# High and low parts of the routing weights in one weight block: two logit products per chunk instead of three, and one more add on VectorE

## Chip, cores and metric

The kernel runs on one NeuronCore of a Trainium2 chip. The metric is the device time of one launch in microseconds (us). The engines are TensorE (PE; its weight loads are shown apart as PEld), VectorE (DVE), ScalarE (ACT), GpSimd (POOL) and SyncE (SP, which only issues transfers here).

## What is computed

Two residual blocks act on x, 8 sequences of 128 tokens with 512 features. In block 0 a language-biased LoRA layer with 8 experts ("cond0") feeds a second LoRA layer whose 15 routing logits choose among 8 experts ("ffn0"). In block 1 a paged attention with 32 query heads and 8 key heads feeds a third LoRA layer ("ffn1"), whose gate is a small network of 32 hidden units. All is float32. The pieces that matter here are the three sets of routing logits:

```python
# cond0: 8 logits per token, with a bias of 5 for the sequence's language, top 2 of 8
logits = jnp.einsum('btd,ed->bte', x, Wr) + bias[:, None, :]
topw, topi = jax.lax.top_k(logits, TOP_K)
...
# ffn0: 15 logits per token, softmax, the 8 largest kept
logits = jnp.einsum('btd,nd->btn', x, router_W) + router_b
probs = jax.nn.softmax(logits, axis=-1)
topk_p, topk_i = jax.lax.top_k(probs, E)
...
# ffn1: 32 hidden units, layer norm, relu, then 8 logits, top 2
h = xf @ gw1.T + gb1
mu = jnp.mean(h, axis=-1, keepdims=True)
var = jnp.mean((h - mu) ** 2, axis=-1, keepdims=True)
h = jax.nn.relu((h - mu) * jax.lax.rsqrt(var + LN_EPS) * ln_gamma + ln_beta)
gates = h @ gw2.T + gb2
```

## The kernel before, in words

The program has three stages, one after the other, each a block in which every engine has its own list of instructions, with a barrier between them: `first_block` (cond0 and ffn0), `attention` (64 steps, 8 key heads by 8 sequences), `last_layer` (ffn1).

**Products in three parts.** Float32 accuracy comes from splitting each operand into a high part, rounded to the fp32r type, and a low part, the rest. ScalarE writes the high parts, VectorE (for some weights GpSimd) the low parts. A product is then three matmuls in one sum: high by high, high by low, low by high. `mm3` (line 285) issues them; its lines 287, 288 and 289 are the rows named L287, L288 and L289 in the profile, in all stages.

**A LoRA layer on TensorE.** The 1024 tokens are two halves of 512, which is the width of one matmul. The 512 features are four chunks of 128, which are summed. `hidden(h)` makes the 128 expert activations of a half (12 matmuls), `logits(h)` the routing logits with one row for each logit (8, 15 or 32 rows; 12 matmuls), `base(h, o)` one of four blocks of outputs (12 matmuls). `turn_logits` (line 320, its row is L325) turns the logits so that the tokens lie on the partitions, with eight transposes. `turn_gates` (L341) turns the gates back, and `experts` adds the LoRA part.

**Where the logits go.** ScalarE copies the two rows of logits from PSUM into `wk.hg` (`layer_logits_scalar`, L419), TensorE turns them into bank 7 of PSUM, and VectorE reads them from there: L622 in cond0, L639 in ffn0, L1303 in ffn1. From there a chain of small VectorE operations, each linked to the one before through a semaphore, makes the gates: `top2_gates` (L429 to L447) in cond0 and ffn1, L641 to L658 in ffn0. It ends with `widen_gates` (L457), for which `turn_gates` waits. In ffn1 the chain has a detour: the 32 hidden units (`ghid`) go through the layer norm, L1304 to L1316, with the root taken on GpSimd (L1257), back to TensorE for `gate_turn` (L1350) and `gate_out` (L1356), and only then through `top2_gates`; `count` (L1363) counts tokens per expert and waits for that.

**Orders written out by hand.** `layer_tensor` (line 353), used for cond0 and ffn0, issues hidden(0), logits(0), logits(1), hidden(1), turn_logits, base(0, 0), base(0, 1), base(0, 2), turn_gates(0), base(0, 3), then the experts. `last_layer` issues for ffn1: 32 transposes of the attention's output (L1344), then it waits for the low parts of four blocks and issues logits(0), waits for the low parts of all eight blocks (L1292, semaphore `blk_lo`) and issues logits(1), hidden(0), turn_logits, hidden(1), base(0, 0), gate_turn, base(0, 1), gate_out, base(0, 2), base(0, 3), count.

**What else is in these queues.** In cond0 ScalarE computes sines of rotary angles (L212, L213) ahead of its copies of the logits; VectorE makes the angles. In ffn0 VectorE has the rotary tables (L237) ahead of L639; two of its four buffers have to be stored by SP first. In ffn1 GpSimd adds x1's high and low parts into x (L1259, 128 by 4096 elements) once sixteen loads that SP issues at the stage's start have landed.

Of the kernel before, what the change touches and what calls it, by code (L numbers as in the profile page):

```python
# [31 lines left out]
P = 128  # L32
# [208 lines left out]
class Layer:  # L241


    def __init__(self, sb, name, routes, placed=None):

        self.name, self.routes = name, routes
        self.route_w = sb(name + "_route_w", [P, CT, routes])
        self.route_hi, self.route_lo = (sb(name + n, [P, CT, routes], F32R) for n in ("_route_hi", "_route_lo"))
        if placed:
            w, b = slice(0, LW), slice(LW, LW + DM)  # L250
            self.w_hi, self.w_lo = (part[:, w].rearrange("p (c n) -> p c n", c=CT) for part in placed)
            self.b_hi, self.b_lo = (part[:, b] for part in placed)
            return
        self.w_hi, self.w_lo = sb(name + "_w_hi", [P, CT, DM + P], F32R), sb(name + "_w_lo", [P, CT, DM + P], F32R)
        self.b_hi, self.b_lo = sb(name + "_b_hi", [P, DM], F32R), sb(name + "_b_lo", [P, DM], F32R)
# [40 lines left out]
class LayerTensor:  # L296
# [14 lines left out]
    def logits(self, h):  # L311

        L = self.L
        self.pe.wait_ge(self.wk.route_lo_done, self.k + 1)
        for c in range(CT):
            ins = mm3(self.pe, self.ps[0:L.routes, 7 - h, :], (L.route_hi[:, c, :], L.route_lo[:, c, :]),
                      (self.x_hi[h][:, c, :], self.x_lo[h][:, c, :]), c == 0, c == CT - 1)
        ins.then_inc(self.wk.logits_wide, 1)

    def turn_logits(self):  # L320

        n = self.L.routes
        self.pe.wait_ge(self.wk.logits_copied, 2 * self.k + 2)
        for b in range(SEQS):
            ins = self.pe.transpose(self.ps[:, 7, b * n:b * n + n], self.wk.hg[0:n, b // 4, (b % 4) * P:(b % 4) * P + P], self.ident[0:n, 0:n])  # L325
        ins.then_inc(self.wk.logits_done, 1)
# [85 lines left out]

def layer_logits_scalar(act, k, ps, L, wk):
# [3 lines left out]
    for h in range(2):  # L417
        act.wait_ge(wk.logits_wide, 2 * k + h + 1)
        act.activation(wk.hg[0:L.routes, h, :], ps[0:L.routes, 7 - h, :], ACT.Copy).then_inc(wk.logits_copied, 1)  # L419
# [41 lines left out]
def first_block(nc, t, ps, cst, ones, prob, ahead, x1_split, rope_tab, mask_tab):  # L461
    ident, iota = cst[:, C_ID:C_ID + P], cst[:, C_IOTA:C_IOTA + EXP]
    with ExitStack() as ctx:
# [84 lines left out]
        def _(act):  # L548
# [3 lines left out]
            for h in range(2):  # L552
# [3 lines left out]
                if h == 0:  # L556
                    act.activation(L[0].b_hi[:, :], raw_b[:, :], ACT.Copy).then_inc(w_hi_done, 1)
                    act.wait_ge(route_in, 32)
                    for k in range(2):
                        act.activation(L[k].route_hi[:, :, :], L[k].route_w[:, :, :], ACT.Copy).then_inc(wk.route_hi_done, 1)  # L560
# [24 lines left out]
        def _(dve):  # L585
# [13 lines left out]
            for h in range(2):  # L599
# [4 lines left out]
                if h == 0:  # L604
                    dve.wait_ge(w_hi_done, CT + 1)
                    dve.tensor_tensor(L[0].b_lo[:, :], raw_b[:, :], L[0].b_hi[:, :].bitcast(F32), ALU.subtract).then_inc(wk.split_w, 1)
                    for k in range(2):
                        dve.wait_ge(wk.route_hi_done, k + 1)
                        dve.tensor_tensor(L[k].route_lo[:, :, :], L[k].route_w[:, :, :], L[k].route_hi[:, :, :].bitcast(F32),
# [12 lines left out]
            link(dve.scalar_tensor_tensor(out=lg0[:, :, :], in0=bias0[:, :, :], scalar=5.0,  # L622
                                          in1=ps[:, 7, 0:SEQS * EXP].rearrange("p (b e) -> p b e", b=SEQS),
                                          op0=ALU.mult, op1=ALU.add))
            top2_gates(dve, link, lg0, iota, t2, lambda: dve.wait_ge(exp_out, 1), exp_in, 2.0)
            link(dve.tensor_tensor(wk.gate[:, :, :], t2["hot_g"][:, :, 0, :], t2["hot_g"][:, :, 1, :], ALU.add))
            widen_gates(dve, wk)
            for h in range(2):
                layer_gated_vector(dve, 0, h, ps, wk)
                for o in range(CT):  # L630
# [8 lines left out]
            link(dve.tensor_tensor(lg1[:, :, :], ps[:, 7, 0:SEQS * NR1].rearrange("p (b e) -> p b e", b=SEQS),  # L639
                                   bcast(route_b[:, :], lshape, 1), ALU.add))  # L640
# [571 lines left out]
def last_layer(nc, t, ps, cst, ones, prob, w_hi, w_lo, x1_split, att):  # L1212

    ident, iota = cst[:, C_ID:C_ID + P], cst[:, C_IOTA:C_IOTA + EXP]
    with ExitStack() as ctx:
# [46 lines left out]
        def _(act):  # L1262
# [5 lines left out]
            for b in range(SEQS):  # L1268
                split_block(b)
                if b == 3:  # L1270
                    act.wait_ge(s_small, 48)
                    act.activation(L.route_hi[:, :, :], L.route_w[:, :, :], ACT.Copy).then_inc(wk.route_hi_done, 1)
# [8 lines left out]
        def _(dve):  # L1281
# [8 lines left out]
            for b in range(SEQS):  # L1290
# [3 lines left out]
                if b == 3:  # L1294
                    dve.wait_ge(wk.route_hi_done, 1)
                    dve.tensor_tensor(L.route_lo[:, :, :], L.route_w[:, :, :], L.route_hi[:, :, :].bitcast(F32),
# [6 lines left out]
            link(dve.tensor_tensor(hid[:, :, :], ps[:, 7, 0:SEQS * GH].rearrange("p (b e) -> p b e", b=SEQS), row(0), ALU.add))  # L1303
# [170 lines left out]
```

## Time and profile before

| | us |
|---|---|
| median of three runs | 1293.47 |
| the three runs | 1291.53, 1304.63, 1293.47 |
| the profiled execution | 1292.46 |
| its span (first to last instruction) | 1290.7 |
| first block, to the first instruction of attention | 0 to 106.2 |
| attention | 106.2 to 1236.6 |
| last layer | 1236.6 to 1290.7 |

The profiled execution's own time is 1.8 us longer than its span. Positions such as "68.49" are microseconds from the span's start. A timeline row gives start, duration, engine, line, operation, output and inputs, shape and count, and in brackets how long the engine sat idle before and what ended that. Matmul durations overlap each other, so the cost of a matmul in a stream is read from start to start. Shapes such as 128*15 are rows by columns of the weights, 128x512 the moving operand.

### The profile page before, as it was taken

Reading aid. Unit: us, or ns where it says so; the run is one execution under the profiler, and the core shown is the slowest. Engines: PE = TensorE matmul, PEld = TensorE weight load, DVE = VectorE, ACT = ScalarE, POOL = GpSimd, SP = SyncE. Lnnn points to the kernel's source line nnn. Section 1 sums busy time; section 2 is a strip of 40 time slices with the busy share of each in tenths; the row PEclk is TensorE's granted clock in tenths of the full one; section 3 lists DMA queues with packets and bytes.
Section 4 is the critical chain, followed back from the end, with each engine's and each line's share of the span. In section 5 each row is a group of like instructions: output and inputs, shape, how many; then the busy total and the mean of one; then the engine's idle time right before and its main releaser. Section 6 shows DMA issues by size and latency. Waiting matters only on the chain. (4 is left out here: it accounts for less than half of the span.)

```text
span 1290.7 us, 22384 instructions
## 1 busy us (share of the span) xinstructions
PE 1243.2 (96%) x7280; PEld 1075.0 (83%) x7280; DVE 940.6 (73%) x2086; ACT 844.8 (65%) x2123; POOL 851.4 (66%) x982
## 2 busy tenths in 40 slices
PE   5994799999999999999999999999999999999998
PEld 3773688888888888888888888888888888888867
DVE  6464577777877777777777777777777777777744
ACT  4223677777777777777777777777777777777620
POOL 3505777777777777776777777777777776777402
PEclk9997899999999999999999999999999999999999
DMA  8245233333333333333333333333333333332051
GB/s 294 75 124 183 92 123 115 124 123 113 119 109 99 122 117 122 123 115 117 104 104 123 116 123 123 113 119 110 101 120 118 120 123 113 119 107 90 19 135 66
DMA packets 77364, 150.79 MB, mean 117 GB/s; under 512 B 10816, under 2 KB 31680, under 8 KB 76992
## 3 DMA queue, kind: packets, MB, share of 16 engines
q1 hardware_dynamic: 64960, 115.80, 26.9%
q0 software_dynamic: 12288, 33.57, 8.2%
q8 instruction: 58, 0.95, 0.3%
q14 instruction: 58, 0.48, 0.1%
HBM read 138.32 MB, written 11.01 MB: 116 GB/s over the span
## 5 line engine op out<-in xcount | busy, mean ns | idle before, releaser
L795 POOL DMA_INDIRECT kv<-in_kv,rows x256 | 256.8, 1003 | 106.0 <-POOL rows L790 51.1
L980 DVE CUSTOM_DVE_ANT_0 prob<-ps,mask,r_q 128x640 f32<-128x640 f32 x256 | 225.0, 880 | 87.6 <-PE ps L289 85.3
L887 ACT ACTIVATE prob<-prob,least 128x640 f32<-128x640 f32 x256 | 210.5, 822 | 103.9 <-DVE least L980 103.7
L883 ACT ACTIVATE pt_hi<-ps 128x512 fp32r<-128x512 f32 x320 | 191.7, 599 | 124.8 <-PE ps L1087 124.8
L969 DVE TENSOR_TENSOR pt_lo<-ps,pt_hi 128x512 fp32r<-128x512 f32 x320 | 219.9, 687 | 52.0 <-ACT pt_hi L883 51.8
L1087 PE MATMUL ps<-cst,prob 128*128 128x128 f32 x1280 | 192.3, 273 | 1.0 <-DVE prob L996 0.9
L287 PE MATMUL ps<-w_hi,xs 128*128 128x512 f32 (+1 forms) x512 | 175.6, 343 | 13.4 <-DVE w_lo L961 11.9
L1087 PEld LDWEIGHTS ps<-cst,prob 128*128 128x128 f32 x1280 | 158.0, 141 | 36.4 <-issue 1.3
L287 PE MATMUL ps<-kt_hi,qt_hi 128*128 128x320 f32 x512 | 179.9, 351 | 1.3 <-DVE kt_lo L1046 0.8
L289 PE MATMUL ps<-w_hi,xs 128*128 128x512 f32 (+1 forms) x512 | 174.6, 341 | 0.0
L288 PE MATMUL ps<-w_lo,xs 128*128 128x512 f32 (+1 forms) x512 | 173.6, 339 | 0.0
L289 PE MATMUL ps<-kt_hi,qt_lo 128*128 128x320 f32 x512 | 158.5, 310 | 0.0
L288 PE MATMUL ps<-kt_lo,qt_hi 128*128 128x320 f32 x512 | 157.8, 308 | 0.0
L996 DVE TENSOR_SCALAR prob<-prob,inv 128x640 f32<-128x640 f32 x192 | 140.0, 729 | 6.8
L1123 PE MATMUL ps<-pt_lo,v_hi 128*128 128x512 f32 x320 | 127.7, 399 | 0.6 <-DVE pt_lo L969 0.6
L1120 PE MATMUL ps<-pt_hi,v_hi 128*128 128x512 f32 x320 | 126.0, 394 | 0.0
L1121 PE MATMUL ps<-pt_hi,v_lo 128*128 128x512 f32 x320 | 126.0, 394 | 0.0
L287 PEld LDWEIGHTS ps<-w_hi,xs 128*128 128x128 f32 x512 | 97.2, 190 | 22.8 <-DVE w_lo L961 12.3
L289 PEld LDWEIGHTS ps<-w_hi,xs 128*128 128x128 f32 x512 | 97.3, 190 | 12.1
L1130 PE MATMUL ps<-w_hi,ot_hi 128*128 128x512 f32 x256 | 106.3, 415 | 0.8 <-ACT ot_hi L937 0.8
L288 PEld LDWEIGHTS ps<-w_lo,xs 128*128 128x128 f32 x512 | 97.4, 190 | 8.8
L835 POOL TENSOR_TENSOR v_lo<-kv,v_hi 128x640 fp32r<-128x640 f32 x64 | 100.9, 1577 | 4.1 <-ACT v_hi L914 4.1
(239 smaller groups left out, 2822.2 us busy)
## 6 DMA issues: line engine op xcount, KB each, us to landing
xs<-x_split SPq DMA_DIRECT2D x64, 512.0 KB, 3.3
mask<-mask_tab SPq DMA_DIRECT2D x64, 320.0 KB, 4.1
w_raw<-in_att_w SPq DMA_DIRECT2D x63, 320.0 KB, 2.8
rope<-rope_tab SPq DMA_DIRECT2D x64, 256.0 KB, 3.6
kv<-in_kv,rows POOLq DMA_INDIRECT x256, 2.9
prob<-in_att_w SPq DMA_DIRECT2D x1, 2560.0 KB, 12.6
mask_tab<-mask_part SPq DMA_DIRECT2D x8, 320.0 KB, 2.3
x<-in_x SPq DMA_DIRECT2D x2, 1024.0 KB, 8.2
```

Source lines behind the costliest of these rows:

```text
L287: pe.matmul(out, lhs[0], rhs[0], start=start, stop=False)
L288: pe.matmul(out, lhs[0], rhs[1], start=False, stop=False)
L289: return pe.matmul(out, lhs[1], rhs[0], start=False, stop=stop)
L795: pool.indirect_dma_start(kv[p][:, j, :], None, t["kv"], bass.IndirectOffsetOnAxis(ap=rows[p][:, j:j + 1], axis=0)).then_inc(kv_in[p], 16)
L883: act.activation(out, ps[:, bank, 0:width], ACT.Copy).then_inc(hi_done, 1)
L887: act.activation(prob[:, i.parity, h, :], prob[:, i.parity, h, :], ACT.Exp, bias=least[:, h:h + 1], scale=-1.0, accum_out=den[:, h:h + 1]) ...
L969: dve.tensor_tensor(out, ps[:, bank, 0:width], hi_part.bitcast(F32), ALU.subtract).then_inc(lo_done, 1)
L980: dve.tensor_tensor_reduce(prob[:, p, h, :].rearrange("p (a k) -> p a k", a=2), ps[:, BANK_S + 2 * (h % 2):BANK_S + 2 * (h % 2) + 2, 0:KEY ...
L996: dve.tensor_scalar(prob[:, p, h, :], prob[:, p, h, :], inv[:, h:h + 1], None, ALU.mult).then_inc(normed, 1)
L1087: ins = pe.transpose(ps[:, bank, n * P:n * P + P], block_ap, ident)
L1120: pe.matmul(out, v_hi[v][:, j, :], p_hi, start=(j == 0), stop=False)
L1123: pe.matmul(out, v_hi[v][:, j, :], p_lo, start=False, stop=(j == KT)).then_inc(pv_done, 1)
```

## The change

The two parts of a layer's routing weights lie side by side in one tensor, `route_both`, [128, 4, 2 x routes]. One matmul then multiplies both by the high part of x, a second both by the low part of x, so a chunk takes two matmuls, not three. The result has 2 x routes rows (16, 30, 64): the first half from the high weights, the second from the low ones. ScalarE copies all of them, TensorE turns all of them, and VectorE adds the two halves with one more operation per layer. The product low by low, which was left out before, is now in the sum.

```diff
-        self.route_hi, self.route_lo = (sb(name + n, [P, CT, routes], F32R) for n in ("_route_hi", "_route_lo"))
+        self.route_both = sb(name + "_route_both", [P, CT, 2 * routes], F32R)
+        self.route_hi, self.route_lo = (self.route_both[:, :, j * routes:(j + 1) * routes] for j in range(2))
...
         for c in range(CT):
-            ins = mm3(self.pe, self.ps[0:L.routes, 7 - h, :], (L.route_hi[:, c, :], L.route_lo[:, c, :]),
-                      (self.x_hi[h][:, c, :], self.x_lo[h][:, c, :]), c == 0, c == CT - 1)
+            for part in (self.x_hi, self.x_lo):
+                ins = self.pe.matmul(self.ps[0:2 * L.routes, 7 - h, :], L.route_both[:, c, :], part[h][:, c, :],
+                                     start=(c == 0 and part is self.x_hi), stop=(c == CT - 1 and part is self.x_lo))
         ins.then_inc(self.wk.logits_wide, 1)
...
-        n = self.L.routes
+        n = 2 * self.L.routes
...
+def both_parts(ps, n):
+
+    both = ps[:, 7, 0:SEQS * 2 * n].rearrange("p (b j e) -> p b j e", b=SEQS, j=2)
+    return both[:, :, 0, :], both[:, :, 1, :]
...
-        act.activation(wk.hg[0:L.routes, h, :], ps[0:L.routes, 7 - h, :], ACT.Copy).then_inc(wk.logits_copied, 1)
+        act.activation(wk.hg[0:2 * L.routes, h, :], ps[0:2 * L.routes, 7 - h, :], ACT.Copy).then_inc(wk.logits_copied, 1)
...
+            by_hi, by_lo = both_parts(ps, EXP)
+            link(dve.scalar_tensor_tensor(out=lg0[:, :, :], in0=bias0[:, :, :], scalar=5.0, in1=by_hi,
                                           op0=ALU.mult, op1=ALU.add))
+            link(dve.tensor_tensor(lg0[:, :, :], by_lo, lg0[:, :, :], ALU.add))
...
+            by_hi, by_lo = both_parts(ps, NR1)
+            link(dve.tensor_tensor(lg1[:, :, :], by_hi, bcast(route_b[:, :], lshape, 1), ALU.add))
+            link(dve.tensor_tensor(lg1[:, :, :], by_lo, lg1[:, :, :], ALU.add))
...
-            link(dve.tensor_tensor(hid[:, :, :], ps[:, 7, 0:SEQS * GH].rearrange("p (b e) -> p b e", b=SEQS), row(0), ALU.add))
+            by_hi, by_lo = both_parts(ps, GH)
+            link(dve.tensor_tensor(hid[:, :, :], by_hi, row(0), ALU.add))
+            link(dve.tensor_tensor(hid[:, :, :], by_lo, hid[:, :, :], ALU.add))
```

On TensorE, at the end of logits(1) in ffn0, before the change. `split_hi` and `split_lo` are the parts of the layer's input, `ffn_w_hi` and `ffn_w_lo` those of its weights; the last three rows are the first of hidden(1):

```order
L287 MATMUL ps<-split_hi,ffn_route_hi 15x512
L288 MATMUL ps<-split_lo,ffn_route_hi 15x512
L289 MATMUL ps<-split_hi,ffn_route_lo 15x512
L287 MATMUL ps<-split_hi,ffn_w_hi 128x512
L288 MATMUL ps<-split_lo,ffn_w_hi 128x512
L289 MATMUL ps<-split_hi,ffn_w_lo 128x512
```

And the same place after it:

```order
L318 MATMUL ps<-split_hi,ffn_route_both 30x512
L318 MATMUL ps<-split_lo,ffn_route_both 30x512
L288 MATMUL ps<-split_hi,ffn_w_hi 128x512
L289 MATMUL ps<-split_lo,ffn_w_hi 128x512
L290 MATMUL ps<-split_hi,ffn_w_lo 128x512
```

The three rows of a chunk have become two; what follows them has kept its order. The same holds in cond0 and ffn1.

On VectorE, at the start of the gate chain of ffn1, before the change. `w_lo` is written with the low parts of the attention's output, `ghid` holds the hidden units, `gst` their sums:

```order
L1292 TENSOR_TENSOR w_lo<-ps,w_hi 128x4x128 x4
L1296 TENSOR_TENSOR ffn_route_lo<-ffn_route_w,ffn_route_hi 128x128
L1292 TENSOR_TENSOR w_lo<-ps,w_hi 128x4x128 x4
L1303 TENSOR_TENSOR ghid<-ps,small 128x256
L1304 MEMSET gst 128x8
L1305 TENSOR_REDUCE gst<-ghid 128x8
```

And after it:

```order
L1302 TENSOR_TENSOR w_lo<-ps,w_hi 128x4x128 x4
L1306 TENSOR_TENSOR ffn_route_both<-ffn_route_w,ffn_route_both 128x4x32
L1302 TENSOR_TENSOR w_lo<-ps,w_hi 128x4x128 x4
L1314 TENSOR_TENSOR ghid<-ps,small 128x256
L1315 TENSOR_TENSOR ghid<-ps,ghid 128x256
L1316 MEMSET gst 128x8
L1317 TENSOR_REDUCE gst<-ghid 128x8
```

One operation, the second reading of PSUM, has come in between the first add and the layer norm; the low part of the weights is written into its half of the block, with the same number of elements.

## Rows read from the trace of the kernel before

**Rows 1.** The page's first part: the span and TensorE's busy time.

```profile
span 1290.7 us, 22384 instructions
PE 1243.2 (96%) x7280; PEld 1075.0 (83%) x7280; DVE 940.6 (73%) x2086; ACT 844.8 (65%) x2123; POOL 851.4 (66%) x982
```

**Rows 2.** Timeline of TensorE in ffn0, and the first ScalarE instruction of attention.

```profile
60.04 0.39 PE L287 MATMUL ps<-split_hi,ffn_route_hi 128*15 128x512 f32 x1
...
65.60 0.39 PE L287 MATMUL ps<-split_hi,ffn_w_hi 128*128 128x512 f32 x1
...
68.49 0.67 PE L325 MATMUL ps<-cst,b_hg 15*128 15x15 f32 x8
...
77.59 0.60 PE L341 MATMUL ps<-cst,b_gate_wide 128*128 128x128 f32 x4
...
106.18 5.12 ACT L876 ACTIVATE w_hi<-prob 128x640 fp32r<-128x640 f32 x8 [6.01 <-PEq L463]
```

**Rows 3.** Timeline of VectorE in ffn0.

```profile
66.80 0.68 DVE L237 TENSOR_TENSOR table_part<-turns,normw 128x512 f32<-128x512 f32 x1
69.19 0.28 DVE L639 TENSOR_TENSOR lg<-ps,route_b 128x120 f32<-128x120 f32 x1 [1.71 <-PE ps L325]
...
76.28 0.69 DVE L457 COPY b_gate_wide<-b_gate 128x1024 f32<-128x1024 f32 x1
```

**Rows 4.** Timeline of ScalarE, TensorE and VectorE in cond0.

```profile
25.96 1.05 ACT L419 ACTIVATE b_hg<-ps 8x512 f32<-8x512 f32 x2
...
27.15 0.64 PE L325 MATMUL ps<-cst,b_hg 8*128 8x8 f32 x8
27.72 0.50 PE L287 MATMUL ps<-split_hi,cond_w_hi 128*128 128x512 f32 x1
...
32.84 0.69 DVE L457 COPY b_gate_wide<-b_gate 128x1024 f32<-128x1024 f32 x1
...
36.22 0.60 PE L341 MATMUL ps<-cst,b_gate_wide 128*128 128x128 f32 x4
```

**Rows 5.** Timeline of TensorE in ffn1.

```profile
1241.07 0.40 PE L287 MATMUL ps<-w_hi,ffn_route_hi 128*32 128x512 f32 x1
...
1246.59 0.39 PE L287 MATMUL ps<-w_hi 128*128 128x512 f32 x1
...
1249.43 0.68 PE L325 MATMUL ps<-cst,b_hg 32*128 32x32 f32 x8
1250.04 0.50 PE L287 MATMUL ps<-w_hi 128*128 128x512 f32 x1
...
1256.69 1.05 PE L1350 MATMUL ps<-cst,ghid 128*32 128x128 f32 x8 [0.91 <-DVE ghid L1316]
1257.49 0.47 PE L287 MATMUL ps<-w_hi 128*128 128x512 f32 x1
```

**Rows 6.** Timeline of VectorE and GpSimd in ffn1.

```profile
1241.12 2.48 DVE L1292 TENSOR_TENSOR w_lo<-ps,w_hi 128x512 fp32r<-128x512 f32 x4 [0.20 <-ACT w_hi L1266]
1250.22 0.42 DVE L1303 TENSOR_TENSOR ghid<-ps,small 128x256 f32<-128x256 f32 x1 [6.62 <-PE ps L325]
...
1256.34 0.29 DVE L1316 TENSOR_SCALAR ghid<-ghid 128x256 f32<-128x256 f32 x1
...
1256.99 8.97 POOL L1259 TENSOR_TENSOR x<-x,prob 128x4096 f32<-128x4096 f32 x1 [2.07 <-DMA prob<-x_split]
...
1264.58 1.44 DVE L435 CAST t_where_f<-t_where 128x64 f32<-128x64 uint32 x1
```

**Rows 7.** Timeline of GpSimd and VectorE in cond0: the same cast there.

```profile
28.24 4.17 POOL L222 TENSOR_SCALAR mask_part<-cst,lenm 128x512 f32<-128x512 f32 x2 [6.63 <-DMA mask_tab<-mask_part]
...
30.05 0.23 DVE L435 CAST t_where_f<-t_where 128x64 f32<-128x64 uint32 x1
```

**Rows 8.** Windows at attention's start: length, busy us (count) of PE, PEld, DVE, ACT, POOL, clock, DMA share, GB/s.

```profile
110.00:113.60 3.60, 3.57 (x8) 2.81 (x9) 2.92 (x4) 1.30 (x3) 2.99 (x3) 0.50 0.24 83
113.60:120.00 6.40, 2.77 (x17) 2.06 (x15) 0.69 (x1) 1.38 (x4) 6.31 (x5) 1.00 0.87 298
```

More of the change, by code:

```diff
@@ L559, in _ @@
                     for k in range(2):
-                        act.activation(L[k].route_hi[:, :, :], L[k].route_w[:, :, :], ACT.Copy).then_inc(wk.route_hi_done, 1)
+                        act.activation(L[k].route_hi, L[k].route_w[:, :, :], ACT.Copy).then_inc(wk.route_hi_done, 1)
             tab.sines(act)
@@ L608, in _ @@
                         dve.wait_ge(wk.route_hi_done, k + 1)
-                        dve.tensor_tensor(L[k].route_lo[:, :, :], L[k].route_w[:, :, :], L[k].route_hi[:, :, :].bitcast(F32),
+                        dve.tensor_tensor(L[k].route_lo, L[k].route_w[:, :, :], L[k].route_hi.bitcast(F32),
                                           ALU.subtract).then_inc(wk.route_lo_done, 1)
@@ L621, in _ @@
             dve.wait_ge(wk.logits_done, 1)
-            link(dve.scalar_tensor_tensor(out=lg0[:, :, :], in0=bias0[:, :, :], scalar=5.0,
-                                          in1=ps[:, 7, 0:SEQS * EXP].rearrange("p (b e) -> p b e", b=SEQS),
+            by_hi, by_lo = both_parts(ps, EXP)
+            link(dve.scalar_tensor_tensor(out=lg0[:, :, :], in0=bias0[:, :, :], scalar=5.0, in1=by_hi,
                                           op0=ALU.mult, op1=ALU.add))
+            link(dve.tensor_tensor(lg0[:, :, :], by_lo, lg0[:, :, :], ALU.add))
             top2_gates(dve, link, lg0, iota, t2, lambda: dve.wait_ge(exp_out, 1), exp_in, 2.0)
@@ L638, in _ @@
             lshape = [P, SEQS, NR1]
-            link(dve.tensor_tensor(lg1[:, :, :], ps[:, 7, 0:SEQS * NR1].rearrange("p (b e) -> p b e", b=SEQS),
-                                   bcast(route_b[:, :], lshape, 1), ALU.add))
+            by_hi, by_lo = both_parts(ps, NR1)
+            link(dve.tensor_tensor(lg1[:, :, :], by_hi, bcast(route_b[:, :], lshape, 1), ALU.add))
+            link(dve.tensor_tensor(lg1[:, :, :], by_lo, lg1[:, :, :], ALU.add))
             link(dve.tensor_reduce(st1[:, 0, :], lg1[:, :, :], AX.X, ALU.max))
@@ L1271, in _ @@
                     act.wait_ge(s_small, 48)
-                    act.activation(L.route_hi[:, :, :], L.route_w[:, :, :], ACT.Copy).then_inc(wk.route_hi_done, 1)
+                    act.activation(L.route_hi, L.route_w[:, :, :], ACT.Copy).then_inc(wk.route_hi_done, 1)
             layer_logits_scalar(act, 0, ps, L, wk)
@@ L1295, in _ @@
                     dve.wait_ge(wk.route_hi_done, 1)
-                    dve.tensor_tensor(L.route_lo[:, :, :], L.route_w[:, :, :], L.route_hi[:, :, :].bitcast(F32),
+                    dve.tensor_tensor(L.route_lo, L.route_w[:, :, :], L.route_hi.bitcast(F32),
                                       ALU.subtract).then_inc(wk.route_lo_done, 1)
```

## The prediction

> **What bounds the kernel now.** I read the page's busy times first. TensorE is busy for 1243.2 us of a span of 1290.7, or 96% [rows 1]. So a TensorE instruction taken out tends to count in full. But that is an average in which attention has most of the weight, and attention is left as it is. All the edits lie in cond0, ffn0 and ffn1, so I read the timelines of these three, and asked at each point where TensorE meets another engine which of the two came last.
>
> In ffn0 TensorE runs without a gap from the logits at 60.04 to the turning of the gates at 77.59; neither that row nor the turning of the logits at 68.49 has a wait in brackets [rows 2]. TensorE is the bound there. VectorE's gates are ready at 76.28 + 0.69 = 76.97, only 0.62 us ahead of TensorE [rows 3].
>
> In cond0 TensorE turns the logits at 27.15. ScalarE's copies of them end at 25.96 + 1.05 = 27.01 [rows 4]. The two engines arrive together. The copies are that late because they stand behind the sines in ScalarE's list, not because the logits are late.
>
> In ffn1 TensorE stands idle for 0.91 us before `gate_turn` at 1256.69 and is released there by L1316 of VectorE [rows 5, 6]. The chain there is VectorE's.
>
> **The change, part by part.** Each `logits(h)` loses 4 of its 12 products, each layer 8 of 24. In ffn0 the 24 take 65.60 - 60.04 = 5.56 us, 0.232 each [rows 2]; in ffn1 1246.59 - 1241.07 = 5.52, 0.230 each [rows 5]. Weights with 15 and with 32 columns cost the same, so I price products with 30 and 64 columns alike. Eight fewer are 1.85 us.
>
> Turning twice as many rows: the eight transposes take, to the next matmul, 0.57 us with 8 columns [rows 4], 0.61 with 32, and eight transposes into 128 columns 0.80 [rows 5]. So 16 and 30 columns cost between nothing and 0.04 more, I take 0.02. With 64 columns it is between nothing and 0.19 more; I take 0.07, nearer to the row with 32.
>
> The new add on VectorE: L639 takes 0.28 us [rows 3], L1303 0.42 [rows 6], each for as many elements as the new one, and each reads PSUM as it does. With the hand-over through the semaphore I take 0.32 and 0.46. In cond0, with 64 elements, 0.28 is an upper bound.
>
> *cond0.* TensorE would reach the turning of the logits 1.85 us earlier, at 25.3. But ScalarE's copies still end at 27.01: what stands ahead of them there does not wait for TensorE. So TensorE waits and starts at 27.07 to 27.15. The gates get up to 0.28 later, and were ready at 33.53 against 36.22 [rows 4], 2.7 us early; that cover stays. What ScalarE and GpSimd do behind the exponential (the parts of ffn0's weights) moves by that 0.28 too and has more than that in hand before TensorE needs it. cond0 gives 0.0 (between a gain of 0.1 and a loss of 0.1). All of its 1.85 us becomes a wait.
>
> *ffn0.* TensorE turns the logits 1.85 earlier, at 66.64, and is done 1.83 earlier. VectorE is not free then: the tables keep it until 66.80 + 0.68 = 67.48 [rows 3]. L639 starts at 67.52, not at 69.19, a gain of 1.67. With the new add the gates come 1.67 - 0.32 = 1.35 earlier, at 75.62. TensorE reaches `turn_gates` at 77.59 - 1.83 = 75.76. So 0.14 us of the 0.62 are left, against a hand-over of 0.06 us (L1316 ends at 1256.63, `gate_turn` starts at 1256.69 [rows 5, 6]). No wait appears, but by a hair. From there everything to the stage's end follows TensorE: the outputs, their parts, the stores of x1 and with them the barrier before 106.18 [rows 2], and attention starts that much earlier. ffn0 gives 1.83, or as little as 1.3 if the gates come late.
>
> *ffn1.* logits(0) ends at 1241.07 + 8 x 0.23 = 1242.91. logits(1) needs the low parts of block 7, and VectorE has them at 1241.12 + 2.48 = 1243.60 [rows 6], at which 12 products had just ended before. So TensorE waits 0.75 us and logits(1) starts at 1243.66. It ends at about 1245.6 instead of 1246.59: 1.0 of 1.84 us is left. Turning 64 columns takes back 0.07, the new add 0.46. L1316 then comes 0.45 us earlier, at 1255.9.
>
> What is late next? Behind `gate_out` the same chain meets the cast L435 at 1264.58. It takes 1.44 us and ends at 1266.02, when GpSimd's L1259 ends (1256.99 + 8.97 = 1265.96) [rows 6]. The same cast of as many elements took 0.23 in cond0 [rows 7]. I read this as VectorE held up by GpSimd. L1259 starts when the sixteen loads have landed, and SP issues those from the stage's start whatever the logits do. If the chain reaches the cast 0.45 earlier, it waits 0.45 longer. So ffn1 gives 0.0, between that and 0.45.
>
> Rows 7 do not settle this alone: in cond0 the cast ran within a pair of GpSimd's operations, L222 from 28.24 to 32.41, and wasn't held. The Trainium skill (SBUF — State Buffer, section "SBUF: two separate sides") says that VectorE and GpSimd share a pair of ports, that the one that starts first has it for its whole instruction, and that the other is blocked meanwhile. By that rule the cast ends when L1259 does and ffn1 gives nothing; without it ffn1 would give 0.45. Rows 6 agree with the rule, rows 7 do not, at least for a GpSimd operation of that form. I follow the row of this very place, rows 6.
>
> **Sum.** 0.0 + 1.83 + 0.0, so 1.8 us less. The profiled execution took 1292.46 (1290.7 of span and 1.8 around it), 1.0 less than the median of 1293.47. That one and the two runs that lie near it, 1291.53 and 1293.47, have a mean of 1292.5, and I count from there: 1292.5 - 1.8 = 1290.7.
>
> **The rivals.**
>
> *Every product taken out counts.* For it: 96% [rows 1]. Against it: both meetings in rows 4 and the one in rows 6. Time: 1.83 + 1.83 + (1.84 - 0.07 - 0.46) = 4.97, so 1287.5.
>
> *The cast is not held.* Everything as forecast but ffn1 gives 0.45: 1290.3. For it: rows 7.
>
> *The gates of ffn0 come late.* The hair of 0.08 us breaks, for example because the stores of the tables, for which L237 waits, land some tenths later. TensorE stands before `turn_gates`. It costs up to 0.5: 1291.2.
>
> *Slower: GpSimd's long add overtakes the layer norm in ffn1.* L1316 starts at 1256.34, L1259 at 1256.99 [rows 6]. If the chain came 0.65 us later, L1316 would find GpSimd at work and, held as the cast is, run only after 1265.96. That is 9.6 us late, less the 1.2 that the cast then does not wait; I take 9.0, which gives 1290.7 + 9.0 = 1299.7. It needs the added 0.46 plus the upper bound of 0.19 for the transposes, which is that 0.65, and no gain at all from the products. By my sum the distance grows to 1.1 us instead. Any earlier landing of the loads would decide it as well, and one of the three runs before lies 11 us above the others for a reason that its time alone does not tell.
>
> *The clock falls in cond0.* TensorE now idles for 1.8 us from 25.3. At attention's start, after a gap of 12 us, the granted clock was 0.50 (1.2 GHz) and 8 products took 3.57 us, 0.446 each, where they take 0.23 at 1.00 (2.4 GHz); in the next stretch TensorE was busy for 2.77 of 6.40 us and the granted clock was 1.00 [rows 8]. Eight slow products would cost 8 x 0.21 = 1.7 us and leave 1292.4. The Trainium skill (TensorE: Matmul & The Clock Gate, section "Why this matters for your kernels") warns that idle gaps between bursts of matmuls bring the lower clock back. By that rule this rival is open at 25.3; the second line of rows 8, where a broken-up stretch kept the full clock, speaks against it for a gap this short.
>
> **How the numbers follow.** The forecast gets 0.62, the held cast being wrong 0.12, late gates in ffn0 0.09, all products counting 0.06, the clock 0.05, the overtaking 0.06. The likeliest case is 1290.7. The range has to hold the cases at 1290.3, 1291.2 and 1292.4 and the scatter of runs, which is 1.9 us between the two runs before that agree; it leaves out 1287.5 and 1299.7 with 0.12 between them. That gives 1288.6 to 1293.2. A measurement of this kernel can tell about 1% from no change, that is 13 us. All cases lie within it, so "within 1%" has nearly all the chance: 0.97. Slower by over 1% needs the overtaking and more on top of it, 0.02; faster by over 1% has no case, 0.01.
>
> **What would show it.** Right: in cond0 the turning of the logits starts at 27.1 as before, with a wait of about 1.8 us that ScalarE's L419 ends, and the granted clock stays at 1.00. In ffn0 it starts near 66.6, `turn_gates` near 75.8 without a wait, and attention's first ScalarE instruction near 104.4. In ffn1 the second eight logit products wait about 0.75 us for L1292's line, the layer norm ends some 0.45 us earlier relative to the stage's start, and the cast still ends with GpSimd's add, now after some 1.9 us. Wrong: a wait before `turn_gates` in ffn0, products with 64 columns above 0.23, a cast of 0.23 us in ffn1, products at 0.43 us after the wait in cond0, or attention starting less than 1.5 us earlier.

## The result, and the profile after

The changed kernel takes 1291.43 us, the median of 20 runs (1289.28 to 1292.96). The kernel before takes 1293.62, the median of 20 runs on the same chips. The ratio is 0.9953, with a 95% interval of 0.9934 to 0.9973. So the change is faster by about 0.5%, or 6 us, but the two medians lie only 2.2 us apart. The times of the kernel before say why. They fall into two groups, the lower up to 1298 and the upper from 1301, and one run of 2008.58 lies outside both:

| | runs | lower group, median | upper group, median |
|---|---|---|---|
| before, beside the changed kernel | 20 | 12 at 1292.05 | 7 at 1303.7 |
| before, in the three later comparisons | 89 | 45 at 1292.7 to 1293.1 | 44 at 1302.6 to 1303.8 |
| changed | 20 | 20 at 1291.43 | none |

The kernel before thus has two times, in nearly equal shares, some 11 us apart. Against the lower group the change gains 0.6 us. The rest of the 0.5% is that the upper group is gone. A gain of 0.6 us is at the edge of what these profiles can place: attention, whose instructions the change leaves alone, took between 1128.1 and 1130.4 us in the thirteen profiled executions of this document.

The profiled execution of the changed kernel belongs with the others of its kernel: 1291.63 us, with a span of 1289.8. The line numbers moved: `mm3` is now L288 to L290, the logit products L318, `turn_logits` L327, `turn_gates` L343, ScalarE's copies L427, `widen_gates` L465. TensorE's busy time fell from 1243.2 to 1239.6 us [rows 1], while the span fell by 0.9:

```profile
PE 1239.6 (96%) x7256; PEld 1075.2 (83%) x7256; DVE 942.7 (73%) x2089; ACT 844.7 (65%) x2123; POOL 851.2 (66%) x982
```

**cond0.** ScalarE's copies in the timeline, at the place of [rows 4]:

```profile
26.01 1.05 ACT L427 ACTIVATE b_hg<-ps 16x512 f32<-16x512 f32 x2
```

TensorE's timeline around the turning of the logits:

```profile
25.23 0.40 PE L290 MATMUL ps<-split_hi,cond_w_lo 128*128 128x512 f32 x1
27.20 0.64 PE L327 MATMUL ps<-cst,b_hg 16*128 16x16 f32 x8 [1.58 <-ACT b_hg L427]
27.77 0.50 PE L288 MATMUL ps<-split_hi,cond_w_hi 128*128 128x512 f32 x1
...
28.81 0.51 PE L289 MATMUL ps<-split_lo,cond_w_hi 128*128 128x512 f32 x1
29.11 0.63 PE L290 MATMUL ps<-split_hi,cond_w_lo 128*128 128x512 f32 x1
...
32.45 0.39 PE L289 MATMUL ps<-split_lo,cond_w_hi 128*128 128x512 f32 x1
...
37.81 0.60 PE L343 MATMUL ps<-cst,b_gate_wide 128*128 128x128 f32 x4
```

And the windows, whose columns are the stretch, its length, the busy time of each engine, the granted clock, the DMA share and GB/s:

```profile
27.00:29.00 2.00, 1.80 (x13) 1.62 (x14) 0.98 (x10) 1.34 (x2) 0.77 (x1) 0.99 0.55 218
29.00:32.00 3.00, 3.00 (x8) 2.31 (x8) 2.76 (x25) 0.91 (x3) 2.91 (x2) 0.50 0.29 112
32.00:34.00 2.00, 2.00 (x9) 1.60 (x9) 1.83 (x6) 2.00 (x2) 1.85 (x2) 0.91 0.40 159
```

The turning starts at 27.20, as before, after a wait of 1.58 us for ScalarE. That much was forecast. But from 29.11 the products start 0.43 us apart, not 0.23, and the granted clock is 0.50. The nine steps from 28.81 to 32.45 take 3.64 us, which is 1.55 more than nine at 0.232. `turn_gates`, at 36.22 before [rows 4], starts at 37.81.

**ffn0.** L237 fills four tables through two buffers, so the third and the fourth table wait for the stores of the first and the second. VectorE's timeline after, at the place of [rows 3]; the number in brackets is that wait:

```profile
65.84 1.29 DVE L237 TENSOR_TENSOR table_part<-cos,normw 128x512 f32<-128x512 f32 x2 [2.68 <-DMA rope_tab<-table_part]
68.50 0.70 DVE L237 TENSOR_TENSOR table_part<-sin,normw 128x512 f32<-128x512 f32 x1 [1.36 <-DMA rope_tab<-table_part]
69.11 0.69 DVE L237 TENSOR_TENSOR table_part<-turns,normw 128x512 f32<-128x512 f32 x1
69.71 0.28 DVE L649 TENSOR_TENSOR lg<-ps,route_b 128x120 f32<-128x120 f32 x1
```

The row of before that answers to the second of these, which had 0.19 in brackets:

```profile
66.19 0.69 DVE L237 TENSOR_TENSOR table_part<-sin,normw 128x512 f32<-128x512 f32 x1 [0.19 <-DMA rope_tab<-table_part]
```

TensorE's timeline after, at the places of [rows 2]:

```profile
60.99 0.39 PE L318 MATMUL ps<-split_hi,ffn_route_both 128*30 128x512 f32 x1
...
67.52 0.68 PE L327 MATMUL ps<-cst,b_hg 30*128 30x30 f32 x8
...
77.87 0.66 PE L343 MATMUL ps<-cst,b_gate_wide 128*128 128x128 f32 x4 [1.29 <-DVE b_gate_wide L465]
```

The first instruction of attention on ScalarE after:

```profile
106.17 1.99 ACT L886 ACTIVATE w_hi<-prob 128x640 fp32r<-128x640 f32 x3 [6.04 <-PEq L471]
```

From the first logit product to the turning TensorE takes 6.53 us where it took 8.45 [rows 2], so the products' 1.9 us are there. It had started 0.95 late, and it then waits 1.29 us for the gates. `turn_gates` comes 0.28 later than before, and attention starts at 106.17, where it started at 106.18. In this pair of profiles the first block gives nothing.

VectorE's timeline before has one more row that bears on this, in cond0:

```profile
47.06 1.65 DVE L397 TENSOR_TENSOR b_hg_lo<-b_hg,b_hg_hi 128x512 fp32r<-128x512 f32 x1 [0.70 <-ACT b_hg_hi L410]
```

The same operation takes 0.69 us for the half before it. Here it runs until 0.5 us after the end of GpSimd's subtraction L543 (42.45 + 5.72 = 48.17), and TensorE waits 0.41 us for it. In the changed kernel it takes 0.98 us and TensorE does not wait. So 0.4 of the 1.59 us that cond0 lost by `turn_gates` come back here.

**ffn1.** TensorE, VectorE and GpSimd in the timeline, at the places of [rows 5, 6]. The stage's first transpose starts at 1236.50 (1236.62 before):

```profile
1242.44 0.40 PE L318 MATMUL ps<-w_lo,ffn_route_both 128*64 128x512 f32 x1
1242.93 0.45 PE L318 MATMUL ps<-w_hi,ffn_route_both 128*64 128x512 f32 x1
...
1247.65 0.71 PE L327 MATMUL ps<-cst,b_hg 64*128 64x64 f32 x8
1248.29 0.50 PE L288 MATMUL ps<-w_hi 128*128 128x512 f32 x1
```

```profile
1240.39 2.48 DVE L1302 TENSOR_TENSOR w_lo<-ps,w_hi 128x512 fp32r<-128x512 f32 x4
1248.47 0.42 DVE L1314 TENSOR_TENSOR ghid<-ps,small 128x256 f32<-128x256 f32 x1 [5.60 <-PE ps L327]
1248.93 0.42 DVE L1315 TENSOR_TENSOR ghid<-ps,ghid 128x256 f32<-128x256 f32 x1
...
1255.06 0.29 DVE L1328 TENSOR_SCALAR ghid<-ghid 128x256 f32<-128x256 f32 x1
...
1263.27 1.95 DVE L443 CAST t_where_f<-t_where 128x64 f32<-128x64 uint32 x1
```

```profile
1256.19 8.97 POOL L1269 TENSOR_TENSOR x<-x,prob 128x4096 f32<-128x4096 f32 x1 [2.54 <-DMA prob<-x_split]
```

From the stage's start the layer norm's last step comes at +18.56 us (before +19.72 [rows 6]), the long add at +19.69 (before +20.37). The distance between them grew from 0.65 to 1.13 us. The cast ends with the add, at 1265.22 against 1265.16. The stage is 0.8 us shorter, 53.3 against 54.1 us, and 0.68 of that is the earlier landing of the loads.

### The profile page after: what moved, and what is told of

It reads as the page before. It is cut to its first block and busy times, and to the rows that moved or that the text cites. A ratio compares the mean times of both kernels' runs of the same rounds, so it can differ in the third digit from the quotient of the medians.

```text
span 1289.8 us, 22339 instructions
## 1 busy us (share of the span) xinstructions
PE 1239.6 (96%) x7256; PEld 1075.2 (83%) x7256; DVE 942.7 (73%) x2089; ACT 844.7 (65%) x2123; POOL 851.2 (66%) x982
## 5 line engine op out<-in xcount | busy, mean ns | idle before, releaser
L288 PE MATMUL ps<-w_hi,xs 128*128 128x512 f32 (+1 forms) x512 | 176.1, 344 | 13.5 <-DVE w_lo L971 11.9
L288 PE MATMUL ps<-kt_hi,qt_hi 128*128 128x320 f32 x512 | 179.9, 351 | 1.3 <-DVE kt_lo L1056 0.8
L290 PE MATMUL ps<-w_hi,xs 128*128 128x512 f32 (+1 forms) x512 | 175.3, 342 | 0.0
L290 PE MATMUL ps<-kt_hi,qt_lo 128*128 128x320 f32 x512 | 158.5, 309 | 0.0
L288 PEld LDWEIGHTS ps<-w_hi,xs 128*128 128x128 f32 x512 | 97.6, 191 | 22.9 <-DVE w_lo L971 12.3
L290 PEld LDWEIGHTS ps<-w_hi,xs 128*128 128x128 f32 x512 | 97.4, 190 | 12.1
```

Source lines behind the costliest of these rows:

```text
L288: pe.matmul(out, lhs[0], rhs[0], start=start, stop=False)
L290: return pe.matmul(out, lhs[1], rhs[0], start=False, stop=stop)
```

## Experiments

All times are medians; the ratio is to runs of the kernel before on the same chip. An extra operation writes a buffer that is overwritten afterwards, so nothing is left out of any kernel.

**1. The kernel before, with the long add held back until the layer norm is done.**

```diff
             pool.wait_ge(s_x1, 16 * 2 * SEQS)
+            pool.wait_ge(hid_ready, 1)
             pool.tensor_tensor(x1[:, :, :], x1[:, :, :], x1_lo, ALU.add).then_inc(x1_ready, 1)
```

> The kernel before, with one wait added: GpSimd starts its long add in the last layer only after the layer norm of ffn1 has ended. The arithmetic is unchanged. Theory A (the kernel before has two modes; 7 of its 20 runs lie at 1301 to 1305 because in them the long add starts before the layer norm is done and holds VectorE up for its whole length): every run lies at 1291 to 1294, none above 1296, and the profile has the add at about 1257 as before. Rival B (the runs at 1301 to 1305 come from elsewhere: clock, transfers, chip): about a third of the runs still lie above 1300.

Measured: 1293.43 us, 12 runs from 1291.86 to 1296.87, none in the upper group, beside 18 of 35 runs of before in it. Ratio 0.9973 (0.9944 to 1.0002). A single wait, which adds no speed anywhere, takes the upper group away. Two runs, at 1296.79 and 1296.87, lie above the 1296 that was expected as the limit. GpSimd's timeline shows the wait in action:

```profile
1254.96 8.93 POOL L1260 TENSOR_TENSOR x<-x,prob 128x4096 f32<-128x4096 f32 x1 [1.86 <-DVE ghid L1317]
```

**2. The changed kernel with a longer chain ahead of the layer norm.**

```diff
             link(dve.tensor_tensor(hid[:, :, :], by_lo, hid[:, :, :], ALU.add))
+            for _ in range(4):
+                link(dve.tensor_tensor(cen[:, :, :], hid[:, :, :], hid[:, :, :], ALU.mult))
```

> The changed kernel, with four more operations of 0.46 us in the chain before the layer norm of ffn1 (1.84 us; each writes a buffer that is written again later, so the result stays). The last operation of the layer norm would then start about 0.7 us after GpSimd's long add. Theory A (the add, once started, holds VectorE up until it ends): the layer norm ends only with the add, and the run is 8 to 11 us above the changed kernel in every run, 1299 to 1303. Rival B (no such hold-up): 1.84 us above it at most, 1293.3.

Measured: 1304.05, all 12 runs from 1300.82 to 1306.68. Ratio 1.0037 (1.0007 to 1.0066). That is 12.6 us above the changed kernel, where 8 to 11 were expected. GpSimd and VectorE in the timeline:

```profile
1253.46 8.82 POOL L1269 TENSOR_TENSOR x<-x,prob 128x4096 f32<-128x4096 f32 x1 [0.29 <-DMA prob<-x_split]
```

```profile
1253.65 8.91 DVE L1328 TENSOR_TENSOR ghid<-ghid,small 128x256 f32<-128x256 f32 x1
1262.60 0.42 DVE L1329 TENSOR_TENSOR ghid<-ghid,small 128x256 f32<-128x256 f32 x1
```

The reader sees one operation twice. L1328 starts 0.19 us after GpSimd's add and takes 8.91 us; the next one, of the same shape, starts behind the add and takes 0.42. In the three profiles in which the layer norm is held (experiments 2, 4 and 6), the operation held is one with two tensors as inputs; whether the layer norm's last operation, which has one, can be held as well was not seen.

**3. Both edits together**, in the changed kernel.

```diff
+            pool.wait_ge(hid_ready, 1)
...
+            for _ in range(4):
+                link(dve.tensor_tensor(cen[:, :, :], hid[:, :, :], hid[:, :, :], ALU.mult))
```

> The same four operations, and GpSimd's long add waits for the end of the layer norm. Theory A: the 8 to 11 us are gone; what is left is that the add ends later and holds the cast of the top-2 chain, 1 to 3 us above the changed kernel, 1292.5 to 1294.5. Rival B: no difference from the run without the wait.

Measured: 1294.15 (1292.41 to 1297.06, 12 runs), ratio 0.9972 (0.9943 to 1.0001). The chain is as long as in experiment 2, and the wait alone takes 9.9 us off. The 2.7 us that are left are within the range expected, but not for the reason given: the cast starts after the add here and takes 0.20 us.

**4. The kernel before with one operation more.** The smallest dose of the same edit.

```diff
+            link(dve.tensor_tensor(cen[:, :, :], hid[:, :, :], hid[:, :, :], ALU.mult))
             link(dve.memset(st[:, 2, :], 0.0))
```

> The kernel before with one more operation of about 0.46 us (an elementwise product into a buffer that is overwritten afterwards, nothing is left out) in ffn1's chain between L1303 and L1304. Theory A (the kernel before is a coin toss between GpSimd's long add and the layer norm, with the layer norm at +19.7 us from the stage's start and the add at +18.9 to +20.4): 0.46 us more loads the coin, so nearly all runs lie in the upper cluster, 1301 to 1306, and the profile shows an operation of the layer norm at about 8.9 us. Rival (the two clusters come from elsewhere, such as attention): the share of upper runs stays at about one half and the lower cluster moves by 0 to 0.5 us.

Measured: 1302.91; 7 of 10 runs at 1301.99 to 1307.67, three at 1294.08, 1294.71 and 1297.17. The direction is as expected, but "nearly all" is not, and 7 of 10 beside 12 of 25 of the kernel before is too little to tell the two apart. This one is inconclusive by itself. Its profiled run, one of the upper group at 1307.67, does show the layer norm held once more (L1316 for 8.91 us), with the add 0.39 us ahead of it. The same run shows a second hold, far ahead of the edit, in cond0:

```profile
47.13 3.00 DVE L397 TENSOR_TENSOR b_hg_lo<-b_hg,b_hg_hi 128x512 fp32r<-128x512 f32 x1 [0.70 <-ACT b_hg_hi L410]
```

GpSimd's L543 ran from 43.89 to 49.58 in it. TensorE waited 1.76 us, had a granted clock of 0.55 from 52 to 55 us, and attention started at 109.18, 3.0 us later than before. So the first block of the kernel before is not one number either.

**5. The change in ffn1 alone; 6. the change in cond0 and ffn0 alone.** A flag gives a layer the three products or the two:

```diff
-        L = [Layer(sb, "cond0", EXP), Layer(sb, "ffn0", NR1)]
+        L = [Layer(sb, "cond0", EXP, both=False), Layer(sb, "ffn0", NR1, both=False)]
...
-        L = Layer(sb, "ffn1", GH, (w_hi, w_lo))
+        L = Layer(sb, "ffn1", GH, (w_hi, w_lo), both=True)
```

> The change in ffn1 alone; cond0 and ffn0 keep three products per chunk. Theory A (what the change gives is that the layer norm of ffn1 ends earlier and GpSimd's long add no longer overtakes it; in cond0 it only makes TensorE wait and lowers its clock): no run above 1297, the others as low as those of the changed kernel, 1290 to 1294; the granted clock from 27 to 36 us is 1.00; the layer norm's last operation starts about 18.6 us after the stage's first transpose, not 19.7. Rival B (the gain comes from the products saved in cond0 and ffn0): some runs above 1300 as before, and the rest as before.

> The change in cond0 and ffn0 alone; ffn1 keeps three products per chunk. Theory A: about half of the runs at 1301 to 1305, as before; the others at the level of before (1292 to 1293.5), since the granted clock from 27 to 36 us is 0.81 and ffn0 ends where it ended before. Rival B: no run above 1300, and the median 1.8 us or more below before's lower runs.

Measured: ffn1 alone 1291.64 (1290.26 to 1296.98, 12 runs), ratio 0.9952 (0.9923 to 0.9981), the ratio of the whole change. The first two layers alone 1302.6 (1300.65 to 1304.33, 12 runs, all in the upper group), ratio 1.0037 (1.0008 to 1.0066). The first ran as expected, but for its layer norm at +19.0 us and not at +18.6. For the second about half of the runs were expected in the upper group; all are in it. So, as the kernel stands, all of the gain is ffn1's. The change in the first block alone gains nothing on the kernel before as a whole, though its 1302.6 lies 1.2 us below the upper group there. Attention starts at 105.97 to 106.46 us in the six profiles with it and ScalarE's order unchanged, and at 106.18, 106.21, 106.85 and 109.18 in the four without it. In the profile of the first two layers alone the held operation stands beside GpSimd's add:

```profile
1254.64 8.87 POOL L1277 TENSOR_TENSOR x<-x,prob 128x4096 f32<-128x4096 f32 x1 [0.71 <-DMA prob<-x_split]
```

```profile
1254.88 8.91 DVE L1334 TENSOR_TENSOR ghid<-ghid,small 128x256 f32<-128x256 f32 x1
```

TensorE's timeline and the windows show what follows:

```profile
1264.17 1.89 PE L1369 MATMUL ps<-cst,ghid 128*32 128x128 f32 x8 [9.41 <-DVE ghid L1335]
```

```profile
1264.00:1268.00 4.00, 3.83 (x15) 2.99 (x16) 1.33 (x2) 0.00 (x0) 0.00 (x0) 0.62 0.00 0
1268.00:1272.00 4.00, 4.00 (x26) 3.36 (x25) 0.74 (x9) 0.00 (x0) 0.00 (x0) 1.00 0.02 4
```

TensorE waits 9.41 us and then has four microseconds at a granted clock of 0.62. The stage takes 1299.2 - 1235.7 = 63.5 us, 9.4 more than before's 54.1. The two groups are 9.8 to 11.6 us apart in the four comparisons; where the up to 2 us beyond the 9.4 lie is open, though experiment 4 shows that a run can lose 3 us in cond0 besides. In this kernel the add starts at +18.9 us from the stage's start, where before's profiled execution had +20.4. Why the loads land earlier in some kernels and runs stays open.

**7. The changed kernel with ScalarE's copies in cond0 ahead of the sines**, so that TensorE need not wait for them.

```diff
+            layer_logits_scalar(act, 0, ps, L[0], wk)
             tab.sines(act)
             for k in range(2):
-                layer_logits_scalar(act, k, ps, L[k], wk)
+                if k:
+                    layer_logits_scalar(act, k, ps, L[k], wk)
```

> The changed kernel, with ScalarE's copies of the logits of cond0 ahead of the sines instead of behind them. Theory A (TensorE's wait of 1.6 us for those copies is followed by about 3.5 us at half clock, which eats the saving of ffn0): the turning of the logits in cond0 starts near 25.4 without a wait, the granted clock from 27 to 36 is 1.00 and not 0.81, turn_gates of cond0 is at 34.4 and not at 37.8, and the run is 1.6 to 3.5 us below the changed kernel, 1288 to 1290. Rival B (the drop of the clock comes from something other than the wait): the clock falls at the same place, and the run gains 1.6 us at most from the wait itself.

Measured: 1291.84 (1289.21 to 1295.3, 12 runs), ratio 0.9947 (0.9917 to 0.9977), the time of the changed kernel and not the 1288 to 1290 that was expected. TensorE, VectorE and GpSimd in the timeline:

```profile
24.81 0.66 PE L327 MATMUL ps<-cst,b_hg 16*128 16x16 f32 x8
...
33.91 0.60 PE L343 MATMUL ps<-cst,b_gate_wide 128*128 128x128 f32 x4
...
49.76 0.50 PE L288 MATMUL ps<-b_hg_hi,cond_b_hi 128*128 128x512 f32 x1 [3.64 <-DVE b_hg_lo L399]
```

```profile
44.82 4.89 DVE L399 TENSOR_TENSOR b_hg_lo<-b_hg,b_hg_hi 128x512 fp32r<-128x512 f32 x1 [0.70 <-ACT b_hg_hi L412]
```

```profile
43.51 5.65 POOL L551 TENSOR_TENSOR ffn_w_lo<-raw_w,ffn_w_hi 128x2560 fp32r<-128x2560 f32 x1
```

The wait is gone and the clock stays at 1.00 from 25 to 36. `turn_gates` starts at 33.91, which is 3.9 us earlier than in the changed kernel: the cause of cond0's loss is settled. But the time that was won brings VectorE's L399 (0.69 us elsewhere) behind a GpSimd subtraction of ffn0's weights. It is held until that is done, and TensorE stands for 3.64 us.

**8. The changed kernel with four buffers for the rotary tables**, so that L237 waits for no store.

```diff
-            if j >= 2:
-                dve.wait_ge(self.tab_stored[j % 2], 16 * (j // 2))
+            if j == 2:
+                dve.wait_ge(self.raw_free, 4)
...
-                ins = dve.tensor_tensor(self.part[j % 2][:, :, half * 64:half * 64 + 64], src[:, :, :], w, ALU.mult)
+                ins = dve.tensor_tensor(self.part[j][:, :, half * 64:half * 64 + 64], src[:, :, :], w, ALU.mult)
```

> The changed kernel with four buffers for the rotary tables instead of two (the other two lie in the raw weights' buffer, which is free by then), so that L237 waits for no store. Theory: the 1.3 us by which ffn0's gates come late are the late landing of the second table's store; without it the logits' operations start at about 67.6 instead of 69.1, turn_gates has no wait or one below 0.3 us, attention starts at about 105.0 instead of 106.17, and the time falls by 1.2 us, to about 1290.2. Rival: the lost time has another place as well (VectorE's work ahead of the tables is itself about 1 us late through cond0's slow clock), the wait shrinks but attention starts at 105.8 or later and the time stays within 0.4 us of 1291.4.

Measured: 1289.89 (1289.06 to 1292.75, 10 runs), ratio 0.9942 (0.9911 to 0.9972). VectorE's timeline and a window:

```profile
69.60 0.28 DVE L652 TENSOR_TENSOR lg<-ps,route_b 128x120 f32<-128x120 f32 x1 [2.69 <-PE ps L327]
```

```profile
27.00:36.00 9.00, 8.89 (x31) 7.23 (x32) 5.67 (x38) 5.19 (x6) 7.54 (x4) 0.62 0.34 132
```

VectorE now waits 2.69 us for TensorE, and `turn_gates` at 77.79 has no wait: that L237's waits for the stores made the gates late is shown. Attention starts at 106.04 all the same, not at 105.0; that part is as the rival had it (105.8 or later). In this execution cond0's slow stretch was longer (a granted clock of 0.62 over 27 to 36, where the changed kernel's had 0.81), and `turn_gates` of cond0 came at 39.15. The median is 1.5 us lower, near what was expected, but the profile doesn't show where: of its 1.9 us of span, 1.2 lie within attention. So the mechanism is shown, its worth in time only suggested. This holds for every small difference between an experiment and the changed kernel, since the changed kernel was not run beside the experiments: the lower group of the kernel before was at 1292.05 beside the changed kernel, and at 1292.75 here.

**9. The changed kernel with the long add in three parts**, each behind its own loads, the last two behind the layer norm.

```diff
+            add_blocks(0, 0, 2)
             pool.wait_ge(var_ready, 1)
...
-            pool.wait_ge(s_x1, 16 * 2 * SEQS)
-            pool.tensor_tensor(x1[:, :, :], x1[:, :, :], x1_lo, ALU.add).then_inc(x1_ready, 1)
+            pool.wait_ge(hid_ready, 1)
+            add_blocks(1, 2, 6)
+            add_blocks(2, 6, 8)
```

> The changed kernel with GpSimd's long add of ffn1 in three parts (2, 4 and 2 sequences, each after its own loads, which SP issues in the order of the sequences); the second and third wait for the layer norm. Theory: the cast (L443, 1.95 us there) finds GpSimd between or beyond its parts and takes 0.2 us, so up to 1.7 us are given back: about 1289.7. Rival: the parts together end no earlier than the one add did, the cast or its neighbours are held as before and the time stays at 1291.4.

Measured: 1290.54 (1288.91 to 1291.24, 10 runs), ratio 0.9951 (0.9921 to 0.9981). VectorE's timeline:

```profile
1263.43 0.20 DVE L443 CAST t_where_f<-t_where 128x64 f32<-128x64 uint32 x1
```

The cast takes 0.20 us instead of 1.95, so it was GpSimd's add that held it. Some 0.9 us come out of it, half of what was expected; the stage takes 52.6 us instead of 53.3.

**10. The changed kernel with the waits and holds of experiments 7 to 9, which hid the saved products, removed together** (and ffn0's low weights split by VectorE in pieces instead of by GpSimd); **11. the kernel before with the same edits.** The piece that experiments 7 to 9 don't show:

```diff
-            pool.tensor_tensor(L[1].w_lo[:, :, :], raw_w[:, :, :], L[1].w_hi[:, :, :].bitcast(F32), ALU.subtract).then_inc(wk.split_w, 1)
...
             for h in range(2):
+                dve.wait_ge(w_hi_done, CT + 2 + h)
+                split_next(2 * h)
+                ins = split_next(2 * h + 1)
```

> The changed kernel with the covers removed that the runs so far have shown: in cond0 the logit copies ahead of the sines; ffn0's low weight parts made by VectorE in pieces, not by GpSimd in one long operation; four buffers for the rotary tables (two in the space of the raw weights), so that VectorE waits for no store; in ffn1 GpSimd's add in three parts, the first before the root, the others after the layer norm. Theory A (the saved products count once nothing stands behind them): 5 to 7.5 us below the changed kernel, 1284 to 1286.5, no run above 1290; no wait ahead of turn_gates in ffn0; the cast in ffn1 takes 0.2. Rival B (something else takes their place): 1289 or more.

> The same as the run before it, but with three products per chunk in all three layers and no second add, that is the kernel before with the covers removed. Theory A: 3.5 to 5 us above the run before it, since now nearly all of 24 products of 0.23 us count, less 0.46 for the add in ffn1; no run above 1300. Rival B (the products are hidden anyway): within 1 us of it.

Measured: with two products 1284.96 (1284.01 to 1285.67, 6 runs), ratio 0.9896 (0.9854 to 0.9938); with three products 1291.35 (1289.62 to 1292.52, 12 runs), ratio 0.9946 (0.9919 to 0.9974). TensorE's timeline with two products has no wait at either place:

```profile
24.91 0.66 PE L325 MATMUL ps<-cst,b_hg 16*128 16x16 f32 x8
34.00 0.60 PE L341 MATMUL ps<-cst,b_gate_wide 128*128 128x128 f32 x4
```

Attention starts at 100.88 with two products and at 105.28 with three, 4.4 us apart, and the last stage takes 52.5 and 53.7 us. With these gone the change is worth 6.4 us where it stood at 0.6 against the lower group. This is more than the 3.5 to 5 us expected: 16 products fewer are 3.7 us at 0.232 each, the first block shows 4.4, and of the 7.0 us between the two profiled spans 1.4 lie within attention, which is the same code in both. Where these extra microseconds come from is open. The version with two products and these edits beats both kernels, by 6.5 us the changed one and by 8.1 the lower group of before on its own chip (1293.09).

## Why the prediction was right or wrong

The predicted 1290.7 lies 0.7 below the measured 1291.43, inside the range, and the gain of 0.5% is within 1%. But all three steps of the sum missed in size and cancelled in part, so that the time lies so near is luck. And the 0.5% is over twice the 0.2% that the forecast amounts to (1290.7 against the 1293.47 of the kernel before), from a cause that the forecast did not count.

- **The kernel before as one number.** The step that failed is "That one and the two runs that lie near it, 1291.53 and 1293.47, have a mean of 1292.5, and I count from there". The third run, 1304.63, was half of the kernel. The mechanism was in the text, as the slower rival, with the right place and nearly the right price: 9.0 us, though its own terms, 9.6 less 1.2, make 8.4; experiments 2 and 3 give 9.9. It named L1316 as the operation held, and experiments 2, 4 and 6 show one of the two operations ahead of that. It was applied to the changed kernel alone, where the distance of 0.65 us was said to grow to 1.1, which it did (1.13). What was missed is that the same rival, read against the kernel before, says that a distance of 0.65 us that hangs on when loads land may already fail in some runs, and that the change would then mend it. Experiments 1 to 3 and 6 show it, though no profiled execution of the unedited kernel before lies in the upper group: that its upper runs have this hold follows from the wait of experiment 1, which removed them. Experiment 5 shows that ffn1's part of the change is enough.
- **cond0, 0.0.** The turning at 27.1 and the wait were right (1.58 us, forecast 1.8). "The second line of rows 8 speaks against it for a gap this short" failed: after the 1.58 us the granted clock was 0.50 from 29 to 32 us and 1.55 us were lost. Experiment 7, without the wait, has 1.00 throughout. The rival had the size right (1.7) and a chance of 0.05. A wait alone does not decide it: after the 1.29 us before `turn_gates` in ffn0 of the changed kernel the clock stayed at 1.00. The Trainium skill (TensorE: Matmul & The Clock Gate, section "Why this matters for your kernels") has long idle gaps between bursts of matmuls bring the lower clock back; the trace agrees in kind, but a gap of 1.58 us is shorter than those the page warns of, and here the measurement decides. Rows 8 show a stretch that began at the lower clock and rose; they say nothing about what follows a gap within a busy stretch.
- **ffn0, 1.83.** The products gave their 1.9 us, and the turning of the logits came 0.97 earlier, with cond0's 0.95 lost on the way. The step that failed is "no wait appears, but by a hair". The hair rested on L237 at 66.80, and in the changed kernel the last L237 ended 2.3 us later. Of this 1.0 was there when the first table began (60.66 against 59.63), behind cond0's loss, and 1.2 came from the second store (1.36 against 0.19 us of waiting). The rival for this, late gates, was priced at 0.5 with "some tenths"; with the loss handed on from cond0 it took the whole step. Experiment 8 shows that the waits for the stores were what made the gates late.
- **ffn1, 0.0.** The cast was held until GpSimd's add ended, 1.95 us, forecast 1.9, and experiment 9 confirms the cause. The Trainium skill (SBUF — State Buffer, section "SBUF: two separate sides") describes it as a shared pair of ports that the first taker keeps, for VectorE operations with two inputs in SBUF or in a two-port mode. The prediction gave the rule without this condition. The operations held in experiments 2, 6 and 7, for 8.91, 8.91 and 4.89 us, have two such inputs and agree with it. `logits(1)` waited 0.26 us (1242.93 less 1242.67), forecast 0.75, since this time VectorE's parts came 0.6 us earlier from the stage's start. The layer norm came 1.16 us earlier, forecast 0.45; most of the difference is that same 0.6. The stage gave 0.8, forecast 0.0, because the loads landed 0.68 earlier. That is a shift which no step had in it.
- **Small terms.** Products with 16, 30 and 64 columns took 0.23 us each, as priced. Turning 64 columns cost 0.03 more, where the forecast took 0.07. The new add in ffn1 took 0.46 with its hand-over, as priced.

So the sum "1.8 us less" became 0.9 less in the profiled spans (0.6 less in the medians, against the lower group): nothing from the first block and 0.8 from ffn1.

## What to carry to other kernels

Run the kernel before often enough to see whether its times form one group, before anything is predicted from a median of three. Where they don't, look for two engines that start work within a microsecond of each other, one held by the other; one semaphore wait can turn the toss into an order. Work taken out of TensorE just ahead of a wait buys idle time, and the idle time can cost as much again through the clock: remove the wait first, then the work.

## What was not expected of the hardware

- After a wait of only 1.58 us TensorE ran for over 3 us at the lower clock of 1.2 GHz, beginning 1.9 us after it resumed. After a wait of 1.96 us in experiment 9 it lasted as long; after 2.32 us in experiment 8 it lasted from 27 to beyond 33. After waits of 1.29 us (changed kernel, ffn0) and 1.38 us (experiment 10, ffn1) the granted clock stayed at 1.00.
- A VectorE operation of 0.42 us that starts 0.19 us behind a GpSimd addition of 8.82 us takes 8.91 us. Both read two tensors. GpSimd's L222, with one tensor, does not hold the cast in cond0 for its length. Rows 7 show this less well than the prediction took them to, as the cast at 30.05 starts 0.19 us before the first L222 of the pair ends; but in experiment 4 it lies wholly within one L222 (30.12 in 28.85 to 30.85) and takes 0.20 us, in experiment 11 as well. In five other profiles it took 0.28 to 0.65 us there, for a reason that is open.
- A table store landed later in every profile with the change in the first layers and two buffers: the second wait of L237 is 1.32 to 1.36 us in the changed kernel and in four experiments (in experiment 9 the first is 4.14 us instead of 2.7), and 0.18 to 0.20 in the kernel before and in the three that have its first layers (experiments 1, 4 and 5). In the changed kernel one transfer of instructions, 0.02 MB, runs among the stores at 65 to 66 us; in the kernel before it runs at 60 to 61. That the one delays the other was not tried, and it stays a guess.
